# GpSimd's bias additions paced by the projection's tiles, and the largest output weight sought in eight parts in the steady loop

### What is the reference?

```python
x = L0_attn_x                                     # (1, 2048, 256), float32
# attention, on _layernorm(x)
qkv = x @ W_attn                                  # q: 16 x 16, k: 4 x 16, v: 4 x 64; rope on q and k
scores = jnp.einsum('bkgqd,bkld->bkgql', qg, k) / D_K ** 0.5
probs = jax.nn.softmax(scores, axis=-1)
ctx = jnp.einsum('bkgql,bkle->bkgqe', probs, v)   # 2048 x 1024 in all
attn = ctx @ W_out + b_out                        # W_out 1024 x 256, b_out 256
x = x + attn
# feed-forward part, on _layernorm(x)
x = x + matmul(sigmoid(matmul(h, q(w1).T)) * matmul(h, q(w2).T), q(w3).T)   # q(w): rounded to -1, 0, 1
```

### What does the change do?

GpSimd adds the bias to token tile n only when both parts of the context of tile n are written (`ct_d`), instead of adding to all 16 tiles at once. The magnitude of the output weights is taken in eight parts of 256 columns, one at step 5 of each of blocks 36 to 43, and the parts are combined, and the diagonal for TensorE made, at step 5 of block 44. What follows from it moves forward: TensorE's spreading matmul from step 6 to step 3 of block 62, the power of two from step 7 to step 4, ScalarE's writing of WO from step 1 of block 63 to step 7 of block 62, and VectorE's two completions from steps 2 and 5 of block 63 to steps 1 and 4.

```diff
--- before.py
+++ after.py
@@ -30,6 +30,7 @@
 ACCW = 2 * DV + 1
 VW = ACCW + 1
 POOLW = (448, 448)
+WABS_AT = 36
 FCH = [(i * P, min(P, FF - i * P)) for i in range((FF + P - 1) // P)]
 HALF = FF % P
 LASTF = len(FCH) - 1
@@ -92,6 +93,7 @@
         KB = sb("KB", [P, 4, 512], bf16)
         WS = sb("WS", [P, 16], fp32)
         AM = sb("AM", [P, 2], fp32)
+        AW = sb("AW", [P, 8], fp32)
         YS = sb("YS", [P, 1], fp32)
         WC = sb("WC", [P, 8], fp32)
         SC = sb("SC", [P, 8], fp32)
@@ -495,12 +497,17 @@
                     nc.gpsimd.tensor_tensor(PR[:, s % 4, 0:width], PF[:, s % 4, 0:width], PHI[:, s % 4, 0:width],
                                             ALU.subtract).then_inc(r_pool, 1)
 
+            def add_bias(n):
+
+                pool.wait_ge(ct_d, n + 1)
+                nc.gpsimd.tensor_tensor(XS[:, n, :], XS[:, n, :], BO[:, :], ALU.add).then_inc(bo_p, 1)
+
             for b in range(NB - 2):
                 pool_block(b)
 
             pool.wait_ge(bo_in, 16)
             for n in range(NT):
-                nc.gpsimd.tensor_tensor(XS[:, n, :], XS[:, n, :], BO[:, :], ALU.add).then_inc(bo_p, 1)
+                add_bias(n)
 
         @block.scalar
         def _(act):
@@ -631,7 +638,7 @@
                         absolute(g)
                     if b == NB - 3 and s in (2, 3, 6):
                         sum_abs((2, 3, 6).index(s))
-                    if s == 1 and b == NB - 1:
+                    if s == 7 and b == NB - 2:
                         act.wait_ge(wo_scale, 1)
                         nc.scalar.activation(WO[:, 0, :, :].rearrange("p c n -> p (c n)"), WR, ACT.Copy,
                                              scale=WC[:, 5:6]).then_inc(wo_hi, 1)
@@ -877,24 +884,30 @@
                                                       ALU.mult, ALU.add)))
                     nc.vector.reciprocal(WS[:, 12:15], WS[:, 8:11]).then_inc(wgam, 1)
                     dve.wait_ge(wgam, 1)
-                if at in (3, 4):
-                    dve.wait_ge(wo_in, 16)
-                    need(step(nc.vector.tensor_reduce(AM[:, at - 3:at - 2], WR[:, (at - 3) * 1024:(at - 2) * 1024], AX.X,
-                                                      ALU.max, apply_absolute_value=True)))
                 if at == 4:
-                    spread(WC, wo_amax)
-                if at == 7:
                     dve.wait_ge(wo_all, 1)
                     need(step(nc.vector.tensor_reduce(WC[:, 1:2], PS[:, 5, 0:P], AX.X, ALU.max)))
                     power_of_two(WC, wo_scale, 2.0 ** 13)
                     dve.wait_ge(dch, count[0])
                     nc.vector.tensor_tensor(YS[:, :], WC[:, 6:7], SC[:, 6:7], ALU.mult).then_inc(wo_scale, 1)
-                if at in (10, 13):
-                    h = slice((at - 10) // 3 * OC // 2, ((at - 10) // 3 + 1) * OC // 2)
+                if at in (9, 12):
+                    h = slice(0, OC // 2) if at == 9 else slice(OC // 2, OC)
                     dve.wait_ge(wo_hi, 1)
                     nc.vector.scalar_tensor_tensor(
                         out=WO[:, 1, h, :], in0=WR.rearrange("p (c n) -> p c n", c=OC)[:, h, :], scalar=WC[:, 5:6],
                         in1=WO[:, 0, h, :], op0=ALU.mult, op1=ALU.subtract).then_inc(wo_lo, 1)
+
+            def largest_weights(k):
+
+                if k == 0:
+                    dve.wait_ge(wo_in, 16)
+                if k < 8:
+                    step(nc.vector.tensor_reduce(AW[:, k:k + 1], WR[:, k * 256:(k + 1) * 256], AX.X,
+                                                 ALU.max, apply_absolute_value=True))
+                else:
+                    need(count[0])
+                    need(step(nc.vector.tensor_reduce(WC[:, 0:1], AW[:, :], AX.X, ALU.max)))
+                    nc.vector.tensor_scalar(DG[:, :], ID[:, :], WC[:, 0:1], None, ALU.mult).then_inc(wo_amax, 1)
 
             def low_part(t):
 
@@ -926,6 +939,8 @@
                         second_max(g - 1)
                     if s == 1 and ahead >= 1:
                         largest(b + 1)
+                    if s == 5 and WABS_AT <= b <= WABS_AT + 8:
+                        largest_weights(b - WABS_AT)
                     if ahead < 2:
                         weights(8 * (1 - ahead) + s)
 
@@ -1228,7 +1243,7 @@
 
                 for s in range(2, STEPS):
                     ahead_scores(b, s)
-                    if s == 6 and ahead == 1:
+                    if s == 3 and ahead == 1:
                         pe.wait_ge(wo_amax, 1)
                         pe.wait_ge(x2_read, PAIRS * NB)
                         nc.tensor.matmul(PS[:, 5, 0:P], ONES[:], DG[:], start=True, stop=True).then_inc(wo_all, 1)
```

### What does the profiler show before the change?

One profiled execution on the slowest core, in us unless ns is written; L12 is line 12 of the kernel. 1 busy time (PEld: TensorE's weight loads), 2 busy tenths in 40 slices (PEclk: granted clock), 3 DMA queues, 4 the chain that ended last, 5 costly groups with the idle time before them and its releaser, 6 DMA issues.

```text
span 1145.7 us, 29834 instructions
## 1 busy us (share of the span) xinstructions
PE 1098.5 (96%) x11290; PEld 787.2 (69%) x11290; DVE 1019.3 (89%) x2277; ACT 912.5 (80%) x1253; POOL 536.3 (47%) x560
## 2 busy tenths in 40 slices
PE   5879999999999999999999999999999999799898
PEld 3427777777777777777777777777777776587655
DVE  6778999999999999999999999999999998976575
ACT  4468888888888888888888888888888889665462
POOL 7745555555555555555555555555555554700000
PEclk9979999999999999999999999999999999899999
DMA  6341110111220000000000000000000000000001
GB/s 190 97 127 36 34 48 20 29 39 40 40 83 27 3 2 2 2 2 16 2 2 2 2 2 2 2 3 2 3 1 3 2 3 2 4 1 1 1 20 56
DMA packets 24276, 27.22 MB, mean 24 GB/s; under 512 B 6788, under 2 KB 21380, under 8 KB 23812
## 3 DMA queue, kind: packets, MB, share of 16 engines
q1 hardware_dynamic: 24132, 25.31, 8.2%
HBM read 17.79 MB, written 6.82 MB: 21 GB/s over the span
## 4 chain that ended last, share of the span: by engine, by line
PE 88%; DVE 6%; ACT 3%; issue 2%; DMA 0%; POOL 0%; DVEq 0%; ACTq 0%; POOLq 0%
PE PS L1168 40%; PE PS L1159 19%; PE PS L1145 10%; PE PS L1135 10%; PE PS L1341 3%; PE PS L1300 2%; PE PS L1354 1%; PE PS L1068 1%; DVE PR L907 1%; PE PS L1108 1%; PE PS L1289 1%; PE PS L1081 1%; ACT PF L690 1%; PE PS L1094 0%; ACT PF L625 0%
## 5 line engine op out<-in xcount | busy, mean ns | idle before, releaser
L495 POOL TENSOR_TENSOR PR<-PF 128x448 f16<-128x448 f32 x496 | 463.5, 935 | 434.6 <-DVE PR L907 434.6
L1168 PE MATMUL PS<-VP,PF 128*128 128x129 f16 x4096 | 561.6, 220 | 1.4 <-DVE PR L907 1.2
L1168 PE MATMUL PS<-VP,PR 128*128 128x129 f16 x4096 | 558.9, 220 | 0.0
L625 ACT ACTIVATE PF<-PS 128x1024 f32<-128x1024 f32 x512 | 522.9, 1022 | 8.7 <-PE PS L1159 8.7
L907 DVE TENSOR_TENSOR PR<-PF 128x576 f16<-128x576 f32 (+1 forms) x512 | 456.6, 892 | 44.9 <-ACT PF L625 44.0
L1168 PEld LDWEIGHTS PS<-VP,PR 128*128 128x128 f16 x4096 | 401.0, 98 | 104.8 <-issue 0.6
L1168 PEld LDWEIGHTS PS<-VP,PF 128*128 128x128 bf16 x4096 | 401.2, 98 | 57.9 <-DVE PR L907 2.9
L601 ACT ACTIVATE AB<-PS 128x512 f32<-128x512 f32 x512 | 306.2, 599 | 101.6 <-DVE MX L819 74.3
L819 DVE CUSTOM_DVE_ANT_0 AB<-PS,AB 128x512 f32<-128x512 f32 x512 | 348.1, 681 | 13.7 <-PE PS L1145 8.5
L1159 PE MATMUL PS<-QC,KA 99*128 99x512 bf16 x1024 | 306.2, 380 | 6.2 <-ACT PF L625 4.2
L1135 PE MATMUL PS<-KB,QC 96*128 96x512 bf16 x256 | 98.9, 386 | 7.8 <-DVE QC L798 2.9
(11 more groups left out here) (125 smaller groups left out, 729.5 us busy)
## 6 DMA issues: line engine op xcount, KB each, us to landing
QC<-MPT SPq DMA_DIRECT2D x252, 0.8 KB
q_parts<-PT SPq DMA_DIRECT2D x8, 384.0 KB, 3.4
QC<-q_parts SPq DMA_DIRECT2D x24, 128.0 KB, 3.5
XS<-x_dram SPq DMA_DIRECT2D x4, 512.0 KB, 6.2
out_dram<-XS SPq DMA_DIRECT2D x16, 128.0 KB, 1.7
QC<-q_parts SPq DMA_DIRECT2D x24, 64.0 KB, 2.3
QC<-q_parts SPq DMA_DIRECT2D x42, 32.0 KB, 2.1
WO<-cos_t_dram SPq DMA_DIRECT2D x2, 512.0 KB, 12.1
```

Of the source, the lines that this page charges most:

```text
L495: nc.gpsimd.tensor_tensor(PR[:, s % 4, 0:width], PF[:, s % 4, 0:width], PHI[:, s % 4, 0:width], ALU.subtract).then_inc(r_pool, 1)
L625: nc.scalar.activation(PF[:, s % 4, :].rearrange("p (k n) -> p k n", k=2), SCO[:, 2 * (s % 2):2 * (s % 2) + 2, :], ACT.Exp).then_inc(e_don ...
L1168: last = nc.tensor.matmul(ACC[:, i, :], p[:, s % 4, col:col + P], VP[:, 2 * s + k, kv_of(b), 0:ACCW], start=(s == 0 and k == 0 and i % 2 = ...
```

### How long did it take before?

| | |
|---|---|
| median of 3 runs | 1146.16 us (1145.44 to 1147.65) |
| profiled execution, own time | 1147.51 us |
| its span | 1145.7 us |
| mean granted clock of TensorE | 0.99 |
| TensorE matmul busy | 1098.5 us (96%) |
| VectorE busy | 1019.3 us (89%) |
| ScalarE busy | 912.5 us (80%) |
| GpSimd busy | 536.3 us (47%) |
| DMA | 27.22 MB, mean 24 GB/s |

### Did it help?

New time over old: 0.9949, so faster.

| | before | after |
|---|---|---|
| median | 1146.16 us (5 runs, 1145.30 to 1147.65) | 1140.98 us (5 runs, 1138.79 to 1141.43) |
| ratio of the times | | 0.9949, 95% interval 0.9935 to 0.9964 |
| profiled execution, own time | 1147.51 us | 1141.10 us |
| its span | 1145.7 us | 1139.2 us |
| VectorE busy | 1019.3 us | 1014.0 us |

The kernel is 5.2 us faster, by the interval 4.1 to 7.4 us. The two profiled executions differ by 6.5 us of span.

What follows compares the result with a forecast made beforehand. TensorE was taken to set the pace until about 976 us, VectorE in the last two query blocks. -5.0 on the path + 0.5 steady loop + 0.3 projection = -4.2 us, giving 1142.0 us, range 1139.6 to 1145.2.

Steps and rivals of the forecast that it cites:

- What bounds the stretch: Last two query blocks: VectorE sets the pace, busy 7.89 of 8 us from 984 to 992 us, TensorE 4.36 at clock 0.80.
- The work removed: Last two query blocks: two reductions of 1.21 us, their combination of 0.15 and the diagonal of 0.68 leave, about 3.2 us.
- The burst: Last two query blocks: without GpSimd's sixteen additions, four low parts lose about 0.5 us each, the normalisation 0.5: 2.5 us.
- 5.0 of 5.7 us on the path: Last two blocks: of 5.7 us VectorE work saved, 5.0 counted, as ScalarE's scaling of output weights only moves one block earlier.
- The steady loop: Eight reductions at 0.35 us each and the chain's end, 0.9 us, mostly absorbed by VectorE's 0.63 us gap per block; charged 0.5 us.
- The projection: Additions run beside VectorE, which waits for TensorE at each tile; charged 0.3 us for tiles with the second norm on the path.
- the two charges: Time given back: 0.5 us in the steady loop for reductions and chain end, 0.3 us in the projection for additions.
- the part off the path: Last two blocks: of 5.7 us of VectorE saved only 5.0 counted, as ScalarE's scaling of the output weights stays.

### Why was the prediction right?

**The main cause.** In the last two of 64 attention blocks VectorE sets the pace, and the change made its chain there 6.0 us shorter (5.98, from the first low part of 1024 columns, at about 976 us, to the addition of the second projected tile; this is the stretch below). Two things did it in about equal parts. First, GpSimd's sixteen bias additions no longer run as a burst beside it: operations in that stretch, among them low parts of 1.66 to 1.76 us that take 1.20 us alone, became 3.4 us shorter in all. Second, two reductions of the output weights of 1.21 us, their combination and the diagonal left it, 2.9 us. Each was run alone: pacing the additions alone gave 1143.83 us and moving the weights alone 1143.70 us, against 1145.81 for the kernel before beside them; both together gave 1140.98 us against 1146.16.

**What bounds the stretch.** The prediction said VectorE, from 7.89 of 8 us busy while TensorE had 4.36 at a clock of 0.80. Right, and it was tested against the clock: with TensorE filled up in its waits, the clock stayed at 1.00 from 988 to 996 us where it had been 0.56 to 0.59, VectorE's chain up to 1000 us kept its length (23.61 us against 23.60), and the kernel took 1145.87 us, no change.

**The work removed.** The two reductions, their combination and the diagonal were put at 3.2 us of VectorE; it was 2.9. The diagonal was taken at its contended 0.68 us, of which 0.40 was the burst's: with the additions paced it takes 0.28 us.

**The burst.** What VectorE loses beside GpSimd's additions was put at 2.5 us and measured 3.4 us. The prediction counted four low parts and the normalisation, and left out the diagonal and two small operations beside the same burst, 0.8 us together. That the burst is the cause is shown by the run in which only the additions were paced: the low parts fell to 1.20 us, the normalisation from 0.94 to 0.41 and the diagonal to 0.28. By the Trainium skill, SBUF — State Buffer, section "SBUF: two separate sides", an instruction of GpSimd that reads SBUF and one of VectorE with two SBUF inputs, or in a mode that uses both its ports, take turns on one pair of ports, "an exclusive lock, not a bandwidth split". The traces agree with which operations suffer: low parts (two SBUF inputs) 1.20 us without the burst and 1.66 to 1.76 beside it, the reduction (one input) 1.21 us with and without the burst, and VectorE's addition of the projected tile, which reads PSUM, 0.48 us with the additions beside it as without.

**5.0 of 5.7 us on the path.** The prediction held 0.7 us back because ScalarE's scaling of the output weights stays and only moves to the block before. Of the 6.2 us that the two terms measured, 5.98 came off the path, so too much was held back, and the move is not neutral. With both parts of the change but the writing left in the last block, the stretch was 5.21 us shorter than before (36.69 against 41.90): VectorE waited 2.65 us for ScalarE instead of 1.59, so 1.06 us of the 6.2 were not on the path. The move itself then took that wait from 2.65 to 0.66 us, as ScalarE writes largely in a stretch in which it otherwise waits for TensorE (2.07 us), and raised the wait at the first context part of the projection from 0.51 to 1.70 us, as VectorE's second completion of the output weights stands one step earlier: 0.8 us gained on balance.

**The steady loop.** Eight reductions of 256 columns and the end of their chain moved there and were charged with 0.5 us; measured nothing. A block with the reduction takes 14.35 us, as one without, and the first low part of 1024 columns starts between 976.05 and 976.48 us in the three kernels with the eight reductions and between 976.19 and 976.72 us in the three without. The estimate of 0.35 us for one was low (0.41), and that of 0.9 us for the end of the chain high (0.15 for the combination and 0.38 for the diagonal), but the reduction costs VectorE little: the normalisation behind it, pushed out of GpSimd's way, takes 0.43 us instead of 0.76.

**The projection.** The additions, now one per tile beside it, were charged with 0.3 us; measured nothing. From the second projected tile to the end were 127.08 us before and 127.02 us after, each with the fall of the clock that is told below. One operation of 128x256 beside an addition took 0.68 us instead of 0.42, ahead of a wait that took it in.

**The sum.** Forecast -4.2 us (1142.0 us), measured -5.2 us by the medians and -6.5 us between the profiled spans. The mechanism was right and the sizes were off by up to 0.9 us each: the burst 0.9 too small, the two charges 0.8 too large, the part off the path 0.5 too large, the work removed 0.3 too large. All but the last made the forecast too cautious; against the 5.98 us of the stretch it is 1.8 us short, and that the median lies within about 1 us of it probably owes something to the clock, as follows. Of the 6.5, 0.46 is start-up time that varies as well between kernels whose start-up is the same code, and 5.98 is the stretch. The median gain is smaller than that probably because of a fall of TensorE's clock behind the first wait for the second norm, which costs about 1.6 us and was in three of the six traces: the profiled execution after has it, at 1141.10 us, and two more lie at 1141.0 and 1141.4 us against 1138.8 and 1139.5 for the other two, of which no record of that stretch was read.

**The two parts together.** The stretch is shorter by 2.32 us with the pacing alone, by 1.26 us with the weights moved alone, and by 5.98 us with both; by the medians 2.0, 2.1 and 5.2 us. With pacing alone, 1.04 of the 3.37 us saved turn into waiting behind ScalarE's writing of the output weights, which the other part moves out of the way. That writing stood behind a copy of TensorE's result and began 1 us later than its scale was ready; TensorE ran at a clock of 0.58 just before, and how much of the wait is the clock's was not tested. With the weights alone, the reductions, which the burst does not touch, make room for operations that it makes longer, by about 5.4 us in all instead of 3.4, and the burst lasts 24.5 us instead of 20.5. Each half thus hides a part of the other's gain.

### What carries over to other kernels?

Work of GpSimd that nobody waits for is not always free: look at which VectorE operations, those with two SBUF inputs first, run beside it, compare their duration with that of the same operation elsewhere in the trace, and put the GpSimd work beside a stage where VectorE waits or reads PSUM. Count all operations of the stretch, the small ones too, and take the removed ones at their uncontended time, or the contention is left out in one place and counted as work in another. A low clock beside a gap is not yet a cause; fill the gap, see whether the time moves, and look where the gap went.

### What did the runs show of the hardware?

- In one and the same burst it was first the additions alone that lost, and then both sides, by who had begun. From 977 to 984 us the additions took 1.7 us each and the low parts beside them 1.21 us; there a low part had begun just ahead of the addition (980.45 against 980.47 us). From 986 us on an addition was under way when the low part began (986.38 against 986.73 us), the low part took 1.66 us, and the addition behind, which began during it, 1.71. An addition alone takes 0.73 us, a low part alone 1.20 us. Where the two alternate, from 992.90 to 996.23 us, one of each passes in 1.67 us, less than the 1.93 us that they take alone one after the other.

```profile
977.04 5.20 POOL L503 TENSOR_TENSOR XS<-XS,BO 128x256 f32<-128x256 f32 x3
```

- The clock was at 1.2 GHz for a part of 1028.6 to 1038.6 us in the kernel before (granted 0.83 over the whole) and stayed at 2.4 GHz in the same stretch of the run with filled waits, whose code there is the same. Both lines are of the windows from the second projected tile on:

```profile
1028.62:1038.62 10.00, 8.28 (x56) 6.36 (x53) 7.03 (x16) 6.20 (x10) 0.00 (x0) 0.83 0.01 2
```

```profile
1028.54:1038.54 10.00, 8.28 (x71) 6.97 (x69) 7.38 (x18) 7.87 (x12) 0.00 (x0) 1.00 0.00 0
```

  The busy time of TensorE is the same 8.28 us, but it holds 71 recorded matmuls instead of 56. From the second projected tile to the end the kernel takes 127.08 us with the fall and 125.36 without (in the other runs 127.02 and 126.86 with it, and 125.41 and 125.43 without). In the kernel after, where it fell too, TensorE had waited 1.24 us for ScalarE just ahead; with the output weights written late, where it held, 1.23 us. The Trainium skill, TensorE: Matmul & The Clock Gate, section "What's actually happening", has the gate's observation run freely, without regard to the kernel's start; the traces agree in that the clock falls over the same code in one execution and not in another, while what decides it no run here shows.
